# A two-layer block on one core: a buffer of its own for the second pass, later fills, and an opening by halves of the tokens

## The edit

- The opening works on tiles 0 to 3 alone: x is loaded in two halves, the norm, the transposes, the modulation and the low parts are made for the first half, `wqkv_lo` in two parts (keys and values, then queries), and the projections wait for these. c has a semaphore of its own and is not waited for together with the constants and scales.
- The second half's norm, transposes and modulation stand in steps -2 to 2; its projections and key norm come 3 steps later (`REST_LATE`).
- The rest of layer 0's modulation and its gates move to steps -1 to 6, layer 1's modulation, its gates and its load from the unit loop to steps 8 to 12 and to the opening's end of SP's queue. Buffers that the opening needs now share memory with later ones of the attention.
- At the end of the attention the row transposes and the router come later, `up(0)` one step earlier; the count and the spread stand behind the output rows of their step; sigmoids and weights move to step 134.
- In the unit loop half 1's transposes move from unit 3 to 5, the router from 6 to 8, the count from 10 to 13, the combine transposes from 13 to 16; half 0's state layer comes one or two units earlier.
- The last norm's rows get a buffer of their own (`xn_r`), stored from ScalarE's queue; the norms of the first half (second) and the second half (first) are taken in one pass over 8 tiles behind unit 33, and their transposes change places. The inverse roots of the token norms get columns of their own (`LNC`).

```diff
-TRANSPOSE_ROWS = (127, 128)
-ROUTE = 130
-COUNT = 133
-FIRST_UP = 134
+TRANSPOSE_ROWS = (130, 131)
+ROUTE = 132
+FIRST_UP = 133
+COUNT = 135
 SPREAD = 136
+LNC = 20
+REST_LATE = 3
+INPUT_BANKS = ((1, 3), (3, 6))
...
     for half in range(PHASES):
-        s = n - (FIRST if half == 0 else PHASE * (half - 1))
+        s = n - (FIRST if half == 0 else PHASE * (half - 1) + (REST_LATE if half == 1 else 0))
...
+        xn_r = keep("xn_r", [P, NT, D])
...
         @block.sync
-            sp.dma_start(ccol[:], c_d).then_inc(setup_loaded, 16)
+            sp.dma_start(ccol[:], c_d).then_inc(c_loaded, 16)
+            sp.dma_start(wmod[:, :, 0:2 * D], wmod_d[:, 0, :, 0:2 * D]).then_inc(first_mod_loaded, 16)
             sp.dma_start(const[:], const_d).then_inc(setup_loaded, 16)
-            sp.dma_start(wmod[:, :, 0:2 * D], wmod_d[:, 0, :, 0:2 * D]).then_inc(first_mod_loaded, 16)
-            sp.dma_start(qks[:], qk_scale_d).then_inc(setup_loaded, 16)
             sp.dma_start(wqkv_raw[:], w_attn_d[0]).then_inc(wqkv_raw_in, 16)
+            sp.dma_start(qks[:], qk_scale_d).then_inc(scales_loaded, 16)
             sp.dma_start(wmod[:, :, 2 * D:], wmod_d[:, 0, :, 2 * D:]).then_inc(rest_mod_loaded, 16)
             sp.dma_start(wo_raw[:], w_out_d[0]).then_inc(wo_raw_in, 16)
+            sp.dma_start(wmod1_t[:], wmod_d[:, 1, :, :]).then_inc(mod1_loaded, 16)
...
             for u in range(1, 4):
                 load_combine(u)
-            sp.dma_start(wmod1_t[:], wmod_d[:, 1, :, :]).then_inc(mod1_loaded, 16)
...
-            for h in range(2):
-                sp.wait_ge(rows_normed, 16 + 4 * h)
-                if h == 1:
-                    sp.wait_ge(ln_normed, NT + 4)
-                sp.dma_start(rows1[:, 4 * h:4 * h + 4, :], xn_h[:]).then_inc(rows_stored, 16)
...
         @block.gpsimd
             pool.wait_ge(wqkv_high, 1)
-            pool.wait_ge(ln_normed, NT)
-            nc.gpsimd.tensor_tensor(wqkv_lo[:], wqkv_raw[:], wqkv_hi[:], ALU.subtract).then_inc(wqkv_ready, 1)
+            for cols in (slice(HPG * HD, QKV), slice(0, HPG * HD)):
+                nc.gpsimd.tensor_tensor(wqkv_lo[:, :, cols], wqkv_raw[:, :, cols], wqkv_hi[:, :, cols],
+                                        ALU.subtract).then_inc(wqkv_ready, 1)
...
+            pool.wait_ge(ln_normed, NT + 2)
             shifted_rows(1)
...
         @block.scalar
-            act.dma_start(x[:], x_d.rearrange("(t p) d -> p t d", p=P)).then_inc(x_loaded, 16)
-            act.wait_ge(setup_loaded, 48)
+            act.dma_start(x[:, 0:4, :], x_rows[:, 0:4, :]).then_inc(x_loaded, 16)
+            act.dma_start(x[:, 4:8, :], x_rows[:, 4:8, :]).then_inc(x_rest_loaded, 16)
+            act.wait_ge(c_loaded, 16)
...
-            modulate_input()
+            for kc in range(KC):
+                modulate_input(0, kc)
...
+                if n in (1, 2):
+                    modulate_input(1, n - 1)
...
+            def store_rows(h, act_count):
+                act.wait_ge(rows_normed, act_count)
+                if h == 1:
+                    act.wait_ge(ln_normed, NT + 4)
+                act.dma_start(rows1[:, 4 * h:4 * h + 4, :], xn_r[:, 4 * h:4 * h + 4, :]).then_inc(rows_stored, 16)
...
-            normalise_rows(3, tiles_of(0))
             keep_rows(1)
+            act.wait_ge(x_kept, 4)
+            normalise_rows(4, (6, 7))
+            normalise_rows(4, tiles_of(0), last=True)
+            store_rows(0, 18)
             for kc in range(KC):
-                modulate(3, 1, 4, kc, SUMS[0] + kc)
-            act.wait_ge(x_kept, 4)
-            act.wait_ge(rows_stored, 16)
-            normalise_rows(4, (6, 7))
+                modulate(3, 1, 0, kc, SUMS[1] + kc)
...
         @block.vector
+                if n == -2:
+                    dve.wait_ge(x_rest_loaded, 16)
+                    link(stats(lambda t: x[:, t, :], tiles_of(1)))
+                    variances(tiles_of(1))
+                if n == -1:
+                    root_steps(tiles_of(1), NEWTON)
+                    normalise(lambda t: x[:, t, :], xn_a, tiles_of(1))
...
+                if n == 2:
+                    input_lows(1)
...
-                if n == 131:
+                if n == 132:
                     chosen_experts(0)
-                if n == 132:
                     expert_flags(0)
+                if n == 134:
+                    sigmoids(0)
+                    expert_weights(0)
...
                 if u == 32:
                     link(stats(xt, tiles_of(0)))
-                    variances(tiles_of(0))
-                if u == 33:
-                    root_steps(tiles_of(0), 3)
-                    shifts(tiles_of(0))
                 gated_low(u)
             layer_out_stats(1)
-            variances(tiles_of(1))
-            root_steps(tiles_of(1), 3)
-            shifts(tiles_of(1))
+            variances(range(NT))
+            root_steps(range(NT), 3)
+            shifts(range(NT))
             dve.wait_ge(x_kept, 3)
-            dve.wait_ge(rows_stored, 16)
-            dve.wait_ge(ln_transposed, 12)
             normalise(xt, xn_h, (4, 5))
...
         @block.tensor
-            transpose_input()
-            pe.wait_ge(rest_mod_loaded, 16)
-            mod_columns(wmod0, 0, 2, 0, (3, 4))
-            gate_rows(wmod0, 0, 1).then_inc(mod_done, 1)
-            pe.wait_ge(h_lo, 4)
-            pe.wait_ge(mod_copied, 1)
+            transpose_input(0)
+            pe.wait_ge(h_lo, 2)
...
+                if n == -1:
+                    pe.wait_ge(rest_mod_loaded, 16)
+                    mod_columns(wmod0, 0, 2, 0, (3, 4)).then_inc(cols_done, 1)
+                    gate_rows(wmod0, 0, 1).then_inc(mod_done, 1)
+                if n == 1:
+                    transpose_input(1)
+                    pe.wait_ge(cols_copied, 1)
...
+                if n == 8:
+                    pe.wait_ge(mod1_loaded, 16)
+                    pe.wait_ge(gates0_ready, 1)
+                    mod_columns(wmod1, 1, 3, 0, (0, 1))
+                    mod_columns(wmod1, 1, 3, 4, (3, 4)).then_inc(cols_done, 1)
+                    gate_rows(wmod1, 1, 1).then_inc(mod_done, 1)
+                if n == PHASE:
+                    pe.wait_ge(gates1_ready, 1)
+                    pe.wait_ge(cols_copied, 2)
...
-            pe.wait_ge(rows_normed, 16)
-            both_rows(0)
-            pe.wait_ge(h_full, 12)
-            router(wgate1, E1, 0, 0)
-            pe.wait_ge(rows_normed, 18)
+            pe.wait_ge(rows_normed, 14)
             pe.wait_ge(ln_normed, NT + 2)
             pe.wait_ge(x_kept, 4)
-            both_rows(1)
+            both_rows(xn_h, 0, 1)
             state_in(1)
+            pe.wait_ge(rows_normed, 18)
+            both_rows(xn_r, 0, 0)
             state_out(1)
             transpose_state(1)
+            pe.wait_ge(h_full, 14)
+            router(wgate1, E1, 0, 0)
```

More of the change, by code:

```diff
@@ L150, in bank_plan @@
             take("route", 0)
+        for half in range(2):
+            p, r = divmod(n - YLAG - half, PHASE)
+            if r == 0 and 0 <= p < PHASES:
+                take("y", 2 * p + half)
         if n == COUNT:
@@ L253, in program @@
         weights("under_wo", [P, HPG, D])
[L254 removed]
+        (v_hi, v_lo, prob, pT_hi, pT_lo, oT_hi, oT_lo, r_sb, o_f, mx, negb, rsum, rinv, rqs, gabs) = stage(
             ("v_hi", [P, 16, HD], F32R), ("v_lo", [P, 16, HD], F32R),
@@ L1107, in _ @@
                     norm_part(*chain)
+                if n == -2:
[5 more added lines that the diff above has]
+                    normalise(lambda t: x[:, t, :], xn_a, tiles_of(1))
+                if n == 0:
+                    dve.wait_ge(cols_done, 1)
+                    nc.vector.tensor_copy(modc[:, 0, 4:8], ps[:, 2, 0:4])
+                    nc.vector.tensor_scalar(opc[:, 0, 4:8], ps[:, 2, 0:4], 1.0, None, ALU.add).then_inc(cols_copied, 1)
+                if n == 2:
+                    input_lows(1)
+                rows = ps[:, 1, :].rearrange("p (r d) -> p r d", r=2)
+                for i in range(2):
+                    g = gates[:, 2 * i:2 * i + 2, :]
+                    first = (4, 10)[i]
+                    if n == first:
+                        dve.wait_ge(mod_done, 2 + i)
+                        link(nc.vector.tensor_scalar(g, rows, 0.0, 2.0, ALU.is_ge, ALU.mult))
+                    if n == first + 1:
+                        link(nc.vector.tensor_scalar(g, g, -1.0, None, ALU.add))
+                        link(nc.vector.tensor_tensor(gabs[:], rows, g, ALU.mult))
+                    if n == first + 2:
+                        nc.vector.scalar_tensor_tensor(g, gabs[:], 0.25, g, ALU.max,
+                                                       ALU.mult).then_inc((gates0_ready, gates1_ready)[i], 1)
+                if n == 9:
+                    dve.wait_ge(cols_done, 2)
+                    nc.vector.tensor_copy(modc[:, 1, :], ps[:, 3, 0:8])
+                    nc.vector.tensor_scalar(opc[:, 1, :], ps[:, 3, 0:8], 1.0, None, ALU.add).then_inc(cols_copied, 1)
```

(4 more changed lines are left out.)

244 lines of the change are left out of this document (119 added, 125 removed).

## The program it belongs to

```python
mod = (silu(L0_c) @ L0_wmod).reshape(1, 6, 1, -1)
sa, ca, ga, sb, cb, gb = mod[:, 0], ..., mod[:, 5]      # gates: sign kept, size at least 0.25
h = layernorm(x) * (1 + ca) + sa
x = x + ga * attention(h)         # 16 heads of 128, 4 key heads, query and key norms, causal softmax
h = layernorm(x) * (1 + cb) + sb
x = x + gb * experts0(h)          # one shared and 64 small experts, 6 a token, at most 128 tokens each
...                               # layer 1: its own mod from L1_c, L1_wmod
x = x + ga * state_layer(h)       # u = h B^T, scan over the tokens, y = hs C^T, layer norm
x = x + gb * experts1(h)          # 8 experts of 512, 2 a token
```

## The kernel as it stood

| | us |
|---|---|
| median of 3 runs | 931.58 |
| lowest, highest | 924.52, 932.99 |
| the profiled execution, its own time | 933.74 |
| its span, first to last instruction | 930.8 |

### Its profile

One profiled execution on the slowest core, in us unless ns is written; L12 is line 12 of the kernel. 1 busy time (PEld: TensorE's weight loads), 2 busy tenths in 40 slices (PEclk: granted clock), 3 DMA queues, 4 the chain that ended last, 5 costly groups with the idle time before them and its releaser, 6 DMA issues.

```text
span 930.8 us, 13496 instructions
## 1 busy us (share of the span) xinstructions
PE 789.8 (85%) x4594; PEld 645.8 (69%) x4594; DVE 586.4 (63%) x1346; ACT 444.7 (48%) x975; POOL 248.8 (27%) x180
## 2 busy tenths in 40 slices
PE   4787999989999899998997889999973326999992
PEld 4576788877888778887886787788863123666661
DVE  5547768677686776867785679688892453333333
ACT  3356757657576575766674254246331112333320
POOL 1005201151011610113202356467631003333310
PEclk9979999999999999999999989999995657999997
DMA  4000000100001000002000555456418101111104
GB/s 180 1 14 22 1 1 1 35 24 2 1 1 35 24 1 1 2 1 72 6 1 18 138 179 177 132 159 181 153 38 343 42 23 38 42 44 42 45 13 135
DMA packets 22258, 55.08 MB, mean 59 GB/s; under 512 B 2893, under 2 KB 8398, under 8 KB 21040
## 3 DMA queue, kind: packets, MB, share of 16 engines
q1 hardware_dynamic: 18784, 47.79, 15.4%
q0 software_dynamic: 2208, 5.12, 1.9%
q10 hardware_dynamic: 1200, 1.31, 0.5%
HBM read 49.76 MB, written 5.37 MB: 59 GB/s over the span
## 4 chain that ended last, share of the span: by engine, by line
PE 62%; DVE 24%; DMA 6%; ACT 4%; issue 3%; SPq 1%; POOL 0%; DVEq 0%; POOLq 0%; ACTq 0%
PE ps L1396 12%; PE ps L1397 11%; PE ps L1398 11%; PE ps L1764 9%; PE ps L1503 5%; PE ps L1782 4%; DVE fc L1139 3%; DVE mx L974 2%; DMA wbc<-combine 2%; DMA rows<-xn_h 2%; DVE pT_lo L988 2%; DVE hid_lo L1144 2%; DVE fb L1128 2%; DVE fa L1125 1%; PE ps L1628 1%
## 5 line engine op out<-in xcount | busy, mean ns | idle before, releaser
L680 ACT ACTIVATE prob<-ps,negb,rqs 128x128 f32<-128x128 f32 (+7 forms) x128 | 106.7, 833 | 67.9 <-DVE negb L979 67.1
L669 ACT ACTIVATE pT_hi<-ps 128x512 fp32r<-128x512 f32 (+1 forms) x192 | 88.6, 490 | 60.3 <-PE ps L1503 53.8
L490 POOL TENSOR_TENSOR oT_lo<-o_f,oT_hi 128x512 fp32r<-128x512 f32 x32 | 41.3, 1290 | 284.7 <-ACT oT_hi L755 284.7
L974 DVE TENSOR_REDUCE mx<-ps 128x1 f32<-128x128 f32 (+7 forms) x128 | 96.5, 754 | 22.6 <-PE ps L1495 21.1
L988 DVE TENSOR_TENSOR pT_lo<-ps,pT_hi 128x512 fp32r<-128x512 f32 (+1 forms) x192 | 99.9, 548 | 1.2 <-ACT pT_hi L669 1.1
L1764 PE MATMUL ps<-wgu,xgT 128*128 x184 | 88.3, 604 | 1.0 <-ACT xgT L825 1.0
L1396 PE MATMUL ps<-pT_hi,v_hi 128*128 128x512 f32 x192 | 73.7, 384 | 15.3 <-DVE pT_lo L988 15.3
L1503 PE MATMUL ps<-ident,prob 128*128 128x128 f32 x576 | 85.9, 275 | 0.6 <-DVE qT_lo L1008 0.4
L515 POOL TENSOR_TENSOR w_sp<-w_raw,w_sp 128x768 fp32r<-128x768 f32 x34 | 65.6, 1930 | 56.6 <-ACT w_sp L655 56.6
L1396 PE MATMUL ps<-kT_hi,qT_hi 128*128 128x512 f32 (+1 forms) x192 | 69.9, 364 | 5.4 <-ACT prob L680 3.6
L1398 PE MATMUL ps<-pT_hi,v_lo 128*128 128x512 f32 x192 | 66.8, 348 | 0.0
(11 more groups left out here) (250 smaller groups left out, 2035.9 us busy)
## 6 DMA issues: line engine op xcount, KB each, us to landing
w_raw<-in_ffn SPq DMA_DIRECT2D x34, 384.0 KB, 4.2
wbc<-combine SPq DMA_DIRECT2D x32, 256.0 KB
wgu<-in_gate_up SPq DMA_DIRECT2D x8, 1024.0 KB, 11.6
wdn<-in_down SPq DMA_DIRECT2D x8, 512.0 KB, 7.3
wqkv_raw<-in_w_attn SPq DMA_DIRECT2D x4, 768.0 KB, 4.2
wo_raw<-in_w_out SPq DMA_DIRECT2D x4, 512.0 KB, 3.2
wmod_t<-in_wmod SPq DMA_DIRECT2D x1, 1536.0 KB, 17.9
x<-in_x ACTq DMA_DIRECT2D x1, 1024.0 KB, 7.1
```

The costliest lines, as they stand in the source:

```text
L490: nc.gpsimd.tensor_tensor(oT_lo[:, m % HPG, :], o_f[:], oT_hi[:, m % HPG, :], ALU.subtract).then_inc(oT_lo_done, 1)
L669: nc.scalar.activation(pT_hi[:, unit % NUNITS, 0:nb, qi * P:(qi + 1) * P], ps[:, ROTATING[place % 3], 0:nb * P].rearrange("p (j t) -> p j ...
L680: nc.scalar.activation(prob[:, n % 3, 0:w], ps[:, pair:pair + 2, :].rearrange("p b k -> p (b k)")[:, 0:w], ACT.Exp, bias=negb[:, n % 2:n % ...
L974: nc.vector.reduce_max(mx[:, i:i + 1], ps[:, pair:pair + 2, :].rearrange("p b k -> p (b k)")[:, 0:w], AX.X).then_inc(row_max, 1)
```

## A guess before measuring

TensorE was taken to bound the attention and unit loop, chains of short steps the opening and joint. -1.3 - 9.5 - 10.4 - 2 - 17.7 = -40.9 gave 892.8 from 933.74, 890.6 from the median; forecast 890, range 877 to 906.

## On the chip

New time over old: 0.969, so faster.

The changed kernel takes 903.1 us (median of 4 runs, 900.85 to 903.42) against 932.29 for the kernel before measured beside it (4 runs, 924.52 to 935.25): a ratio of 0.969, with an interval of 0.963 to 0.976. The profiled execution took 903.42 us, its span is 901.1. Forecast was 890, range 877 to 906: the sign and the range hold, but 12 of the 41 us of gain are missing, and the time lies outside the band of 883 to 897 that had been given a chance of 0.60.

What follows compares the result with a forecast made beforehand.

Steps and rivals of the forecast that it cites:

- the worst end that the prediction gave it: Opening: modulation runs slow and POOL's queue holds step 16, net +4 us.
- The joint, -17.7: Behind the unit loop: the 20.10 us row store leaves the chain; state_in 18.4 us earlier, 0.7 lost behind it.
- The unit loop, -10.4: up(4) to up(33): waits for sel_b, wc, gates and layer 1's modulation go, 11.4; row transposes add 1 us.
- units 32 and 33, -2: Variances and Newton steps leave the place ahead of these units' hid_lo, saving 0.8 and 1.2 us.
- rivals one and four: One: unit loop turns removed stops into small waits, 900, chance 0.18; four: loop falls to low clock, 980, 0.02.
- The end of the attention, -9.5: Last steps to up(4): earlier router, last add and combine weights; up(4) at 532.2 instead of 541.8.
- stored near 521: End of the attention: wT stored near 521, combine weights near 526, hid_lo(1) at 530.8.
- The earlier add: End of the attention: last output add ends at 517.8, not 522.52, releasing weight loads 4 to 6 and up(1).
- The opening, -1.3: Start to step 16: first projection 11.3 us earlier, ten of these lost again by step 16.
- (4) Steps 8 to 15 take their 17.4 us: Opening, last step: these steps keep their length after layer 1's modulation in step 8; step 16 starts at 101.
- The store is waited for anyway: Rival: gather or first expert still waits for the row store or the wgu loads; 17.7 lost, 908, chance 0.05.
- The opening keeps what it gains: Rival: moved work falls into TensorE's gaps in the first steps; net -7, 885, chance 0.10.

Runs made afterwards that it cites:

- the two store runs: Changed kernel with the row store back in SP's queue behind the wgu loads: 902.93 us; with the second half's first norm also waiting for it: 922.51 us.
- the mended opening: Changed kernel with layer 1's modulation in TensorE's waits of the opening and VectorE's gate instructions at steps 25 to 27: 893.38 us.
- the run with the last output first: Changed kernel with the last head's output made ahead of the router's key copy on VectorE: 903.21 us.
- the one with all three edits: Changed kernel with layer 1's modulation in the opening's waits, gates at steps 25 to 27, and the last head's output ahead of the router's key copy: 892.65 us.
- the one with the split ahead: The one with all three edits, plus POOL's split of the third unit's weights made ahead of the last head's oT_lo: 893.65 us.

## Afterwards

### Why the prediction held in its range and failed in its opening

That the total stayed within 906 is in part luck: the opening alone went 3.5 us beyond the worst end that the prediction gave it (+7.5 against +4), and only because no other part came near its worst end did the sum hold.

*The joint, -17.7.* Right, in mechanism (the wait put back costs 19.4 us) and in size (-18.5 to state_in, +0.4 behind it).

*The unit loop, -10.4, and units 32 and 33, -2.* Right in size, -10.0 and -3.1, and in the list of waits that went. Behind the loop the waits shrank by 1.9 us, as forecast; the rest is TensorE's work, 6.06 us at a granted clock of 0.73 before and 4.83 at 1.00 after, which the prediction did not have:

```profile
690.00:701.00 11.00, 6.06 (x38) 5.66 (x38) 7.47 (x26) 3.82 (x7) 0.00 (x0) 0.73 0.00 0
```

```profile
681.50:689.40 7.90, 4.83 (x37) 4.22 (x35) 5.34 (x10) 1.75 (x3) 0.00 (x0) 1.00 0.00 0
```

VectorE, 123.90 of 138.20 us busy, did not turn the stops into others; rivals one and four fall. But half of the loop's gain, the modulation, was no gain of the kernel as it stands, as the run that took it back shows.

*The end of the attention, -9.5.* -7.2. The router (at 505.3 on the clock of before) and VectorE's expert chain (done at 516.0; 516.1 was forecast) came as written. Two steps were off. The last sum of the output rows was not ready by 516.3 but near 518.4, since TensorE waited 2.37 us for POOL's oT_lo; so the last add ended at 519.1, not 517.8. And the combine weights were "stored near 521" and loaded "near 526" in the prediction; on the same clock (8.8 us less than that of the trace after) the store was issued at 519.5 and landed at 524.7, and the weights came at 529.5. The loading back took 4.84 us, about the 5 that the prediction left, but the store took 5.22:

```profile
527.92 1.28 SPq L413 DMA_DIRECT2D w_raw<-in_ffn  x3
```

```profile
528.26 5.22 DMA combine<-wT
...
533.49 4.84 DMA wbc<-combine
```

In the kernel before it had landed in 2.3 us, ahead of the three loads of 384 KB that VectorE's last add releases:

```profile
combine<-wT ACTq DMA_DIRECT2D x1, 128.0 KB, 2.3
```

```profile
519.58 0.50 ACTq L637 DMA_DIRECT2D combine<-wT  x1
...
522.54 1.28 SPq L401 DMA_DIRECT2D w_raw<-in_ffn  x3
```

The earlier add, which the prediction counts as a gain, lets these loads out together with the store. In all eleven kernels that have the change the loads are issued within a microsecond of the store, and it takes 4.3 to 5.2 us; no run holds the loads back, so that this is the cause is likely and not shown.

*The opening, -1.3.* Here the step failed that reads "(4) Steps 8 to 15 take their 17.4 us". Everything up to it came within 1.1 us (the first projection with one hT_lo held up by POOL, not, as written, with both behind it): first projection 17.16 for 17.4, tile 4's projection 49.31 (forecast 60.4 on the clock of before, less 11.3: 49.1), step 8's modulation from 67.46 (66.7) to 73.54 (72.5). The steps behind it took 24.98 us, 7.6 more than I let them. By the runs: 3.9 of these are the gate product beside POOL's split, with the low clock after it; 1.9 the other gate work on VectorE, with what is left of the low clock (21.08 at 0.94 against 19.20 at 1.00 without layer 1's gates); 1.8 remain without either (19.20 against 17.37), where the second half's key norm and query copies come three steps later than before, which I did not try alone: the cause of these stays open. I had priced the gates' matmuls on TensorE and not their VectorE instructions at all, and I had used the collision of VectorE with POOL at hT_lo, some sentences earlier in the same part, without asking where else a moved VectorE instruction meets POOL. My upper bound of +4 for the opening named POOL's queue and a slow modulation, not this.

*Rivals.* "The store is waited for anyway" falls by the two store runs. "The opening keeps what it gains" (-7) has the wrong sign for the change as made (+7.5); the mended opening comes near it, with step 16 at 85.57, 5.5 us earlier than before. The first rival's time, 900, came nearest, by another cause.

*Open.* The +1.3 us of steps 16 to 127 come mostly in three pieces of 0.35 us, at steps 63, 79 and 95; the kernel with the modulation back in the units has none of them. I did not follow it.

### What to carry to other kernels

A moved step is priced on every engine that runs a part of it: here TensorE's share of the gates was in the sum and VectorE's 2.5 us were not, and where they landed VectorE had no time to spare: taking them out of steps 8 to 15 gave 2.5 us back, putting them into steps 24 to 31 cost 2.15, although TensorE was the fuller engine there. Before placing a VectorE instruction with two SBUF inputs, look at what POOL does in that stretch; one operand left in PSUM took 3.19 us down to 0.69 here. And a job moved from one full stretch to another is worth only the difference of the two prices; look for the place where the engine that runs it has slack, which for these gates was the unit loop with its two units of lag.

### What the runs showed of the hardware that I had not expected

VectorE is held up by POOL also in tiny instructions with one input: the 128x32 copy topf took 1.69 us instead of 0.18 and ended 0.04 us after POOL's split. In nine of the kernels the start value of an inverse root, 128x4, fell beside such a split and took 1.82 to 1.84 us instead of 0.17; here in the run with the last output first:

```profile
532.10 1.82 POOL L519 TENSOR_TENSOR w_sp<-w_raw,w_sp 128x768 fp32r<-128x768 f32 x1 [2.26 <-ACT w_sp L669]
532.11 1.84 DVE L883 TENSOR_SCALAR rs_y<-rs_in 128x4 int32<-128x4 int32 x1
```

(The Trainium skill, in the section named above, says that copies, casts and `tensor_scalar` can enter a two-port mode and can then contend with GpSimd. The rows agree as far as the hold-up goes; no row shows which mode an instruction ran in.)

The clock's fall after a short wait is not the same each time. In two kernels that are the same up to there, TensorE waited 1.23 us for pT_lo at step 78. In the one with all three edits it went on at the high clock, in the one with the split ahead at the low one (granted clock 1.00, its higher level of 2.4 GHz, and 0.57, most of the time its lower one of 1.2, over four us), and the latter had lost 1.5 us to it after two steps. First the one that kept it:

```profile
317.34 0.50 PE L1439 MATMUL ps<-pT_hi,v_hi 128*128 128x512 f32 x1 [1.23 <-DVE pT_lo L1018]
...
318.14 0.40 PE L1439 MATMUL ps<-kT_hi,qT_hi 128*128 128x512 f32 x1
```

```profile
317.55 0.80 PE L1439 MATMUL ps<-pT_hi,v_hi 128*128 128x512 f32 x1 [1.23 <-DVE pT_lo L1018]
...
319.00 0.63 PE L1439 MATMUL ps<-kT_hi,qT_hi 128*128 128x512 f32 x1
```

The same two kernels parted once more behind the unit loop, where both waited 1.74 us for hid_lo: the granted clock from the end of up(33) to the end of the last down (8 to 9 us) was 1.00 in the first and 0.85 in the second, which lost 1.1 us.

```profile
675.53 0.39 PE L1439 MATMUL ps<-w_sp,hid_hi 128*128 128x256 f32 x1 [1.74 <-DVE hid_lo L1206]
```

```profile
675.70 0.45 PE L1439 MATMUL ps<-w_sp,hid_hi 128*128 128x256 f32 x1 [1.74 <-DVE hid_lo L1206]
```

The two were taken on different chips, so a difference between chips is not ruled out.

So a single profile tells differences of one or two us in one stretch only where the granted clock beside it is the same.
